# Input loads of an eight-core transformer kernel issued in another order, more of them in flight

## The chip, the cores and the metric

The kernel runs on the eight NeuronCores of one Trainium2 chip. Each core takes one of eight sequences (112 tokens of 256 features) and does the whole computation for it; the weights are the same for all. The cores exchange nothing. The metric is the device time of one execution in microseconds (us), that of the slowest core. Core numbers 0 to 3 lie on one die, 4 to 7 on the other.

## What is computed

Four blocks in a row, each added to the running x with a gate. The part that matters here:

```python
x = x + tanh(g_xattn[0]) * attention(layernorm(x), ctx, w_qkv, w_proj, b_proj)   # 16 heads, 375 + 112 keys
x = x + tanh(g_ffn[0]) * experts(layernorm(x), gate_w, e_win, e_vin, e_wout, ws_in, vs_in, ws_out)
    # 16 experts of 128 hidden units, the best 4 of a token weighted, and one shared block of 256
x = x + tanh(g_xattn[1]) * depool(rmsnorm(layernorm(x)) @ W_in.T + b_in, ctx * rms * g_init)
x = x + tanh(g_ffn[1]) * bitlinear(gelu(bitlinear(layernorm(x), W1, b1)), W2, b2)
    # bitlinear: W is divided by the mean of its absolute values, rounded and clipped to -1, 0, 1
```

## The kernel before

Every engine has its program written out by hand; semaphores tie them together. An engine runs its list in order, so an instruction that waits holds back all that stands behind it.

**Stages.** TensorE (PE) first does attention (to about 33 us), then the expert block as nine pairs b = 0 to 8 (eight pairs of experts, and the shared block as the ninth). A pair is `up(b)`, eight matrix products over the x of all tokens, and `down(b)`, two products over what comes out. They are interleaved: up(0), gates, up(1), down(0), up(2), down(1), and so on (L731 to L755). Between up(b) and down(b), ScalarE (ACT) applies silu to one half (`silu_of`, L474, L479) and VectorE (DVE) multiplies it with the other half into hT (`hidden`, L916, L921); down(b) waits for hT. VectorE adds what down(b) gives to x (`add_on`, L934, L943), and ranks the gates between hidden(0) and add_on(0) (L956 to L969). After pair 8 comes a serial tail: W_in, the quantised layer W1, gelu, the quantised layer W2, output.

**ScalarE's other work.** It takes the absolute sums of w1 and w2, each in two halves of 512 KB (`weights_abs`, L453, L457), and later rounds them. Where they stand in its list is fixed:

```python
for half in range(2):
    weights_abs(0, half)          # w1: each waits for its half, in_w1[half]
silu_of(0)
...                               # tanh of the gates
for b in range(1, NB):
    silu_of(b)
    if b <= 2:
        weights_abs(1, b - 1)     # w2: waits for in_w2[b - 1]
```

So both halves of w1 must have come before silu of pair 0, the first half of w2 before silu of pair 2, and the second before silu of pair 3.

**Loads.** SyncE (SP) issues nearly all loads on one queue, in the order of L229 to L283. There are some forty loads; a wait in this list is on an earlier load and so limits how many are in flight. For each pair there are two loads, `ups(b)` (512 KB, semaphore in_ffn[b]) and `downs(b)` (256 KB, in_down[b]), both into the tile ffn_sb. Everything has its own place in memory, so a load never waits for a buffer. The tile names of the profile leave numbers out: w_sb is w1_sb or w2_sb, cst_sb is cst_sb or cst2_sb.

`rows` holds four vectors, sent to all 112 partitions: b_in (R_BIN), b2 of the last layer (R_B2), g_init (R_GI) and b1 (R_B1), 784 KB in all. VectorE reads g_init at L994 (after hidden(2)), b_in at L1002, b2 at L1015 (in pass b = 6 of its loop, ahead of add_on(5) and hidden(7)), b1 in the tail (L1055).

Of the kernel before, what the change touches and what calls it, by code (L numbers as in the profile page):

```python
# [24 lines left out]
T, D = 112, 256  # L25
# [9 lines left out]
NB = (NE + 2) // 2  # L35
H4 = 4 * D
# [28 lines left out]
R_BIN, R_B2, R_GI, R_B1, R_N = 0, D, 2 * D, 3 * D, 3 * D + H4  # L65


def build_program():
# [24 lines left out]
    with ExitStack() as stack:  # L93
# [8 lines left out]
        def bank(i):  # L102
# [90 lines left out]
        in_x, in_cst, in_cst2, in_wv, in_v, in_proj, in_win, in_rows, in_lens, in_pat, in_gate = (  # L193
            sem("in_" + n) for n in "x cst cst2 wv v proj win rows lens pat gate".split())
# [33 lines left out]
        def _(sp):  # L228
# [4 lines left out]
            sp.dma_start(wv[:, :, :], wv_in).then_inc(in_wv, 16)  # L233
            sp.dma_start(lens[0:T, :], lens_in.broadcast_to([T, S])).then_inc(in_lens, 16)
            sp.dma_start(vraw[:, :, :], vctx).then_inc(in_v, 16)
            sp.dma_start(patches[0:T, :], patches_in).then_inc(in_pat, 16)
            sp.dma_start(cst2[:, :], cst2_in).then_inc(in_cst2, 16)
# [20 lines left out]
            ups(1)
            sp.wait_ge(in_win, 16)
            downs(1)  # L260
            sp.wait_ge(in_rows, 16)
            ups(2)
# [17 lines left out]
            for b in range(5, NB):  # L280
                sp.wait_ge(in_ffn[b - 2], 16)
                ups(b)
                downs(b)  # L283
# [515 lines left out]
        def _(dve):  # L799
# [177 lines left out]
            for b in range(2, NB + 1):  # L977
# [190 lines left out]
```

## Time and profile before

| | |
|---|---|
| time, median of 3 runs (lowest to highest) | 82.19 us (81.78 to 83.85) |
| the profiled execution's own time | 81.83 us |
| spans of its eight cores, first to last instruction | 78.9 to 79.9 us |
| PE busy | 86% of the span |
| VectorE, ScalarE, GpSimd busy | 62%, 46%, 23% |
| bytes moved | 13.15 MB, a mean of 165 GB/s over the span |
| granted clock of TensorE | 1.0 of its higher level on seven cores, 0.994 on core 3 |

The page is that of core 1 (span 79.7 us). A span leaves out what lies before the first and after the last instruction: 81.83 less 79.9, or 1.9 us. Busy shares are averages over stages that differ much; what a stage waits for is read in the waits, the chain and the timeline of that stage. Times below are from the span's start of the core that is named.

### The profile page before, as it was taken

To read this page: it belongs to the slowest core of one execution; us is meant where nothing else is said; L and a number is where in the kernel's file an instruction comes from. 1 tells how busy PE (TensorE), PEld (TensorE's weight loads), DVE (VectorE), ACT (ScalarE), POOL (GpSimd) and SP (SyncE) were. 2 spreads that over 40 slices of the span, in tenths; PEclk is the share of its full clock that TensorE was granted. 3 is DMA by queue.
4 is the path that set the end of the run, shared out by engine and by line. 5 is a ranking of instruction groups with operands and counts; after the bars stand their busy time and mean duration, and the time that the engine had idled before them with its cause. 6 is when DMAs were issued, how large, how long until landed. Compare 5 with 4: busy or idle time off the path is not lost.

```text
span 79.7 us, 1931 instructions; the slowest of 8 cores (78.9 to 79.9 us)
## 1 busy us (share of the span) xinstructions
PE 68.5 (86%) x613; PEld 49.2 (62%) x613; DVE 49.4 (62%) x125; ACT 36.8 (46%) x68; POOL 18.0 (23%) x42
## 2 busy tenths in 40 slices
PE   0995899979999889768899999999999989699650
PEld 0322753367788666426799998899999535253430
DVE  3134248967794048453878698817895677599750
ACT  0710114056827841792535536936794822524720
POOL 5136799002109921542000000000000003300000
PEclk9999999999999999999999999999999999999999
DMA  0879899976989699897199999989400000000002
GB/s 0 164 177 297 232 290 187 239 151 47 225 279 279 173 304 286 212 310 230 68 283 218 308 285 301 238 338 228 183 4 0 0 0 0 0 8 0 0 0 58
DMA packets 5387, 13.15 MB, mean 165 GB/s; under 512 B 785, under 2 KB 1634, under 8 KB 5378
## 3 DMA queue, kind: packets, MB, share of 16 engines
q1 hardware_dynamic: 5090, 12.71, 60.0%
q10 hardware_dynamic: 288, 0.33, 1.6%
q8 instruction: 5, 0.08, 0.4%
q14 instruction: 4, 0.03, 0.2%
HBM read 12.92 MB, written 0.11 MB: 163 GB/s over the span
## 4 chain that ended last, share of the span: by engine, by line
PE 57%; DVE 19%; issue 9%; POOL 5%; DMA 4%; ACT 2%; DVEq 1%; POOLq 0%; ACTq 0%
PE banks L714 20%; PE banks L725 10%; PE banks L547 5%; DVE nm L829 4%; DMA xs<-x 4%; PE banks L589 3%; PE banks L562 2%; PE banks L530 2%; PE banks L582 2%; POOL ends L352 2%; PE banks L578 2%; POOL ends L353 2%; PE banks L786 1%; PE banks L766 1%; PE banks L571 1%
## 5 line engine op out<-in xcount | busy, mean ns | idle before, releaser
L589 PE MATMUL banks<-onesb 128*128 128x512 bf16 x51 | 15.0, 423 | 2.0 <-POOL keys L307 1.9
L714 PE MATMUL banks<-xT,ffn_sb 128*128 128x112 f32 x128 | 15.7, 276 | 0.0
L714 PEld LDWEIGHTS banks<-xT,ffn_sb 128*128 128x128 f32 x128 | 15.3, 192 | 0.3
L829 DVE TENSOR_REDUCE nm<-banks 112x2 f32<-112x974 f32 x8 | 9.3, 1170 | 2.3 <-PE banks L547 2.2
L404 ACT ACTIVATE probsT<-banks 125x896 f32<-125x896 f32 x8 | 7.1, 917 | 7.3 <-PE banks L562 7.3
L589 PEld LDWEIGHTS banks<-onesb 128*128 128x128 bf16 x51 | 5.2, 106 | 7.9 <-issue 5.0
L725 PE MATMUL banks<-ffn_sb,hT 128*112 128x256 f32 x36 | 9.4, 383 | 0.2 <-issue 0.2
L943 DVE SCALAR_TENSOR_TENSOR xs<-banks,gsg,xs 112x256 f32<-112x256 f32 x16 | 7.7, 480 | 1.0 <-PE banks L725 0.2
L547 PE MATMUL banks<-keys,queries 32*112 32x487 f32 x32 | 7.3, 604 | 0.4 <-DVE queries L855 0.4
L380 POOL TENSOR_TENSOR rs<-rsum,cst_sb 112x1 f32<-112x1 f32 x1 | 0.6, 605 | 29.4 <-DVE u L1026 29.4
L562 PE MATMUL banks<-shifted,turned_keys 32*125 32x112 f32 x128 | 7.0, 277 | 0.0
L479 ACT ACTIVATE silu<-banks 128x224 f32<-128x224 f32 x8 | 2.9, 357 | 8.4 <-PE banks L714 8.4
L725 PEld LDWEIGHTS banks<-ffn_sb,hT 128*112 128x112 f32 x36 | 5.7, 177 | 1.5 <-issue 0.8
L562 PEld LDWEIGHTS banks<-shifted,turned_keys 32*125 32x125 f32 x128 | 6.2, 183 | 0.3 <-issue 0.2
L846 DVE RECIPROCAL inverse<-banks 128x112 f32<-128x112 f32 x4 | 3.4, 858 | 4.2 <-PE banks L578 4.1
L471 ACT ACTIVATE w_sb<-w_sb,magic,wsc 128x1024 f32<-128x1024 f32 x4 | 4.9, 1235 | 0.6 <-DVE wsc L930 0.6
L921 DVE TENSOR_TENSOR hT<-banks,silu 128x224 f32<-128x224 f32 x8 | 3.1, 385 | 3.4 <-ACT silu L479 3.1
L394 ACT ACT_TABLE_LOAD x3 | 3.8, 1283 | 2.1 <-POOL keys L307 2.0
L571 PE MATMUL banks<-probsT,vst 125*32 125x112 f32 (+1 forms) x128 | 4.1, 263 | 0.1
L571 PEld LDWEIGHTS banks<-probsT,vst 125*32 125x32 f32 (+1 forms) x128 | 2.9, 110 | 0.6 <-issue 0.2
L547 PEld LDWEIGHTS banks<-keys,queries 32*112 32x112 f32 x32 | 2.0, 170 | 1.9 <-issue 1.7
L457 ACT ACTIVATE w1q<-w_sb 128x1024 bf16<-128x1024 f32 x2 | 2.1, 1048 | 2.4 <-DMA w_sb<-w 2.4
(170 smaller groups left out, 101.7 us busy)
## 6 DMA issues: line engine op xcount, KB each, us to landing
ffn_sb<-ffn SPq DMA_DIRECT2D x9, 512.0 KB, 5.3
ffn_sb<-ffn SPq DMA_DIRECT2D x9, 256.0 KB, 5.5
w_sb<-w SPq DMA_DIRECT2D x4, 512.0 KB, 7.8
rows_sb<-rows SPq DMA_DIRECT2D x1, 784.0 KB, 8.4
vraw<-vctx SPq DMA_DIRECT2D x1, 384.0 KB, 8.5
keys<-kctx SPq DMA_DIRECT2D x2, 187.5 KB, 5.8
win_sb<-win SPq DMA_DIRECT2D x1, 257.0 KB, 5.3
wqk_sb<-wqk ACTq DMA_DIRECT2D x1, 256.0 KB, 5.6
```

The costliest lines, as they stand in the source:

```text
L394: a.activation(warm[:, :], ones[:, 0:1], function)
L404: a.activation(probsT[0:CH, g, 2 * h:2 * h + 2, :], PS[0:CH, 4 + 2 * h:6 + 2 * h, 0:4 * T], ACT.Exp, scale=DH ** -0.5).then_inc(s["exp_act ...
L471: a.activation(w_[:, cols], w_[:, cols], ACT.Identity, bias=magic[:, :], scale=wsc[:, 1, k:k + 1])\
L547: last = mm(bank(j)[0:T, 0:KEYS], queries[strip, g, :], keys[strip, g % 2, 0:KEYS], start=True, stop=True)
L562: last = mm(bank(4 + j)[0:CH, c * T:(c + 1) * T], turned_keys[strip, g, c * CH:(c + 1) * CH], shifted[strip, g, :], start=True, stop=True)
L571: last = mm(bank(value_bank(g))[STRIP * j:STRIP * (j + 1), 0:T], vst[0:n_keys, c, g * GH + j, :], probsT[0:n_keys, g, j, c * T:(c + 1) * T ...
L589: mm(bank(to), onesb[:, 0:128], onesb[:, :], start=True, stop=True)
L714: last = mm(bank(b % 3)[:, i * T:(i + 1) * T], ffn[:, b, at:at + HID], from_[:, k * T:(k + 1) * T], start=k == 0, stop=k == 1)
L725: mine = mm(down_bank(b, e)[0:T, 0:D], hT[:, b % 2, e * T:(e + 1) * T], ffn[:, b, 1024 + e * D:1024 + (e + 1) * D], start=not shared or e ...
L829: v.tensor_reduce(nm[0:T, g, 2 * h:2 * h + 2, row], PS[0:T, 2 * h:2 * h + 2, 0:KEYS], AX.X, ALU.max, negate=True).then_inc(s["max_dve"], 1)
L846: v.reciprocal(inverse[:, g * T:(g + 1) * T], bank(value_bank(g))[:, T:2 * T]).then_inc(s["rec_dve"], 1)
L943: v.scalar_tensor_tensor(out=xs[0:T, :], in0=down_bank(b, e)[0:T, 0:D], scalar=weight, in1=xs[0:T, :], op0=ALU.mult, op1=ALU.add, accum_ou ...
```

## The change

The kernel's arithmetic is untouched. Loads are issued in another order and with other waits between them, and the vectors of `rows` are loaded in two parts.

- At the start, vraw goes ahead of lens. The wproj loads wait for in_wv also. The load of cst2 moves behind them.
- After that, ups and downs of pairs 0 to 3 are issued ahead of the halves of w1, and ups(4), downs(4) between the halves of w1; before, pairs 3 and up came after all of w1 and w2. The waits are placed so that a load is issued when the one four places ahead of it has landed, with a few exceptions. Before, a load or pair was issued at one, two or three landings' distance.
- The vectors are in the order b_in, g_init, b2, b1. The first two (224 KB) are loaded between downs(3) and w1, the last two (560 KB) at the very end, behind downs(8), with a new semaphore in_last. VectorE waits for it ahead of the b2 product in pass b = 6; the reads of b1 in the tail come later on the same engine.

```diff
-R_BIN, R_B2, R_GI, R_B1, R_N = 0, D, 2 * D, 3 * D, 3 * D + H4
+R_BIN, R_GI, R_B2, R_B1, R_N = 0, D, 2 * D, 3 * D, 3 * D + H4
...
             sp.dma_start(wv[:, :, :], wv_in).then_inc(in_wv, 16)
+            sp.dma_start(vraw[:, :, :], vctx).then_inc(in_v, 16)
             sp.dma_start(lens[0:T, :], lens_in.broadcast_to([T, S])).then_inc(in_lens, 16)
-            sp.dma_start(vraw[:, :, :], vctx).then_inc(in_v, 16)
             sp.dma_start(patches[0:T, :], patches_in).then_inc(in_pat, 16)
-            sp.dma_start(cst2[:, :], cst2_in).then_inc(in_cst2, 16)
+            sp.wait_ge(in_wv, 16)
             sp.wait_ge(s["wp_zero"], 1)
...
             sp.dma_start(wproj[DH:DH + 1, 0, :], bproj_in).then_inc(in_proj, 16)
+            sp.dma_start(cst2[:, :], cst2_in).then_inc(in_cst2, 16)
...
+            sp.wait_ge(in_ffn[2], 16)
+            sp.dma_start(rows[0:T, 0:R_B2], rows_in[:, 0:R_B2].broadcast_to([T, R_B2])).then_inc(in_rows, 16)
             sp.dma_start(w1[:, 0:H4], w1_in[:, 0:H4]).then_inc(in_w1[0], 16)
-            sp.wait_ge(in_ffn[2], 16)
+            sp.wait_ge(in_down[2], 16)
+            ups(4)
+            sp.wait_ge(in_ffn[3], 16)
+            downs(4)
+            sp.wait_ge(in_down[3], 16)
             sp.dma_start(w1[:, H4:], w1_in[:, H4:]).then_inc(in_w1[1], 16)
...
+            sp.wait_ge(in_ffn[7], 16)
+            sp.dma_start(rows[0:T, R_B2:], rows_in[:, R_B2:].broadcast_to([T, R_N - R_B2])).then_inc(in_last, 16)
             sp.wait_ge(s["y_dve"], 1)
...
                 if b == 6:
+                    dve.wait_ge(in_last, 16)
                     v.tensor_scalar(u[0:T, :], rows[0:T, R_B2:R_B2 + D], tg[0:T, 3:4], None, ALU.mult)\
                         .then_inc(s["u_dve"], 1)
```

SyncE's queue from the load of the vectors on, before. An ffn load of 128x1024 is an ups, one of 128x512 a downs; in_down_1 is the semaphore of downs(1).

```order
L256 DMA rows_sb<-rows 112x1792 [waits in_ffn0]
L243 DMA ffn_sb<-ffn 128x1024 [waits in_down_0]
L246 DMA ffn_sb<-ffn 128x512 [waits in_win]
L243 DMA ffn_sb<-ffn 128x1024 [waits in_rows]
L246 DMA ffn_sb<-ffn 128x512 [waits in_ffn1]
L266 DMA w1_sb<-w1 128x1024 [waits in_down_1]
L268 DMA w1_sb<-w1 128x1024 [waits in_ffn2]
L270 DMA w2_sb<-w2 128x1024 [waits in_down_2]
L272 DMA w2_sb<-w2 128x1024 [waits in_w1_0]
L243 DMA ffn_sb<-ffn 128x1024 [waits in_w1_1]
```

Here w1's second half (L268) has pairs 0 to 2, the vectors and its own first half ahead of it. The same queue in the changed kernel, from ups(2) on:

```order
L245 DMA ffn_sb<-ffn 128x1024 [waits in_ffn0]
L248 DMA ffn_sb<-ffn 128x512 [waits in_down_0]
L245 DMA ffn_sb<-ffn 128x1024 [waits in_ffn1]
L248 DMA ffn_sb<-ffn 128x512 [waits in_down_1]
L269 DMA rows_sb<-rows 112x512 [waits in_ffn2]
L270 DMA w1_sb<-w1 128x1024
L245 DMA ffn_sb<-ffn 128x1024 [waits in_down_2]
L248 DMA ffn_sb<-ffn 128x512 [waits in_ffn3]
L276 DMA w1_sb<-w1 128x1024 [waits in_down_3]
L278 DMA w2_sb<-w2 128x1024 [waits in_w1_0]
L245 DMA ffn_sb<-ffn 128x1024 [waits in_ffn4]
```

W1's second half (L276) now has pairs 0 to 4 ahead of it, and less of the vectors.

VectorE in pass b = 6, before. The read of b2 is the product into u:

```order
L1011 TENSOR_SCALAR dep<-dep,tg 112x256 [waits step_dve]
L1012 TENSOR_SCALAR rs<-rsum,tg 112x1
L1015 TENSOR_SCALAR u<-rows_sb,tg 112x256
L943 SCALAR_TENSOR_TENSOR xs<-banks,gsg,xs 112x256 [waits down_pe,acc_dve] x2
L975 TENSOR_SCALAR w2q<-w2q 128x1024 [waits int_act]
L921 TENSOR_TENSOR hT<-banks,silu 128x224 [waits silu_act]
```

And the same place in the changed kernel:

```order
L1026 TENSOR_SCALAR dep<-dep,tg 112x256 [waits step_dve]
L1027 TENSOR_SCALAR rs<-rsum,tg 112x1
L1031 TENSOR_SCALAR u<-rows_sb,tg 112x256 [waits in_last]
L958 SCALAR_TENSOR_TENSOR xs<-banks,gsg,xs 112x256 [waits down_pe,acc_dve] x2
L990 TENSOR_SCALAR w2q<-w2q 128x1024 [waits int_act]
L936 TENSOR_TENSOR hT<-banks,silu 128x224 [waits silu_act]
```

Nothing moved here but one wait came in, with add_on(5), a clip and hidden(7) queued behind it.

## Rows read from the trace of the kernel before

**Rows 1.** Profile page, chain that ended last: shares of the span by engine.

```profile
PE 57%; DVE 19%; issue 9%; POOL 5%; DMA 4%; ACT 2%; DVEq 1%; POOLq 0%; ACTq 0%
```

**Rows 2.** Waits of core 1: who waited for whom, us in total, times, longest.

```profile
ACT w1q L457 <- DMA w_sb<-w: 2.4, 1, 2.4
```

**Rows 3.** Chain of core 1 in order of time: start us, us, what.

```profile
48.06 1.77 PE banks L714 x16
49.83 0.05 issue
49.88 1.09 PE banks L725 x4
...
61.53 0.87 PE banks L725 x4
```

**Rows 4.** Timeline of ScalarE, core 1: start us, us, engine, line, operation.

```profile
38.75 1.06 ACT L457 ACTIVATE w1q<-w_sb 128x1024 bf16<-128x1024 f32 x1 [2.35 <-DMA w_sb<-w]
...
39.81 0.37 ACT L479 ACTIVATE silu<-pre 128x224 f32<-128x224 f32 x1
...
44.96 1.05 ACT L457 ACTIVATE w2q<-w_sb 128x1024 bf16<-128x1024 f32 x1
```

**Rows 5.** The same silu on core 3, timeline of ScalarE.

```profile
39.76 0.39 ACT L479 ACTIVATE silu<-pre 128x224 f32<-128x224 f32 x1 [2.15 <-DVE pre L906]
```

**Rows 6.** Timeline of VectorE, core 1.

```profile
41.00 0.17 DVE L958 TENSOR_SCALAR gth<-gth 112x16 f32<-112x16 f32 x1
...
49.25 0.38 DVE L921 TENSOR_TENSOR hT<-banks,silu 128x224 f32<-128x224 f32 x1
...
58.15 0.34 DVE L1015 TENSOR_SCALAR u<-rows_sb,tg 112x256 f32<-112x256 f32 x1
...
59.72 0.38 DVE L921 TENSOR_TENSOR hT<-banks,silu 128x224 f32<-128x224 f32 x1
```

**Rows 7.** Profile page, loads: KB each, median us from issue to landing.

```profile
ffn_sb<-ffn SPq DMA_DIRECT2D x9, 512.0 KB, 5.3
ffn_sb<-ffn SPq DMA_DIRECT2D x9, 256.0 KB, 5.5
w_sb<-w SPq DMA_DIRECT2D x4, 512.0 KB, 7.8
rows_sb<-rows SPq DMA_DIRECT2D x1, 784.0 KB, 8.4
```

**Rows 8.** L272 (second half of w2) on core 1: its issue, and its landing.

```profile
L272 SPq DMA_DIRECT2D w_sb<-w x1: 328/328/328, 33.4 to 33.4; - x1
DMA to landing us min/median/max: 7.8/7.8/7.8
```

**Rows 9.** The same load on core 4.

```profile
L272 SPq DMA_DIRECT2D w_sb<-w x1: 328/328/328, 30.9 to 30.9; - x1
DMA to landing us min/median/max: 6.3/6.3/6.3
```

**Rows 10.** Windows, core 1: busy by engine; last three are PEclk, DMA share, GB/s.

```profile
16.00:20.00 4.00, 3.45 (x63) 2.75 (x57) 2.79 (x5) 2.42 (x5) 0.50 (x2) 1.00 0.72 100
...
24.00:28.00 4.00, 3.61 (x98) 2.98 (x86) 1.03 (x2) 3.13 (x5) 3.67 (x4) 1.00 0.81 226
28.00:32.00 4.00, 3.71 (x46) 2.61 (x46) 2.71 (x4) 1.17 (x6) 0.74 (x3) 1.00 1.04 291
...
36.00:40.00 4.00, 3.38 (x28) 3.05 (x28) 2.14 (x7) 1.65 (x5) 0.44 (x2) 1.00 0.54 155
```

**Rows 11.** Windows, core 0.

```profile
24.00:28.00 4.00, 3.51 (x94) 2.88 (x82) 0.94 (x2) 3.13 (x6) 3.68 (x4) 1.00 0.65 175
```

**Rows 12.** Core 1, ffn_sb from 53 to 54 us: ups(8), downs(8), with landings.

```profile
L243 SPq DMA_DIRECT2D ffn_sb<-ffn x1: 328/328/328, 53.0 to 53.0; - x1
L246 SPq DMA_DIRECT2D ffn_sb<-ffn x1: 431/431/431, 53.4 to 53.4; - x1
...
DMA to landing us min/median/max: 4.0/4.1/4.3
```

More of the change, by code:

```diff
@@ L191, in build_program @@
         hqT = sb("hqT", [128, 8 * T], BF16)
-        in_x, in_cst, in_cst2, in_wv, in_v, in_proj, in_win, in_rows, in_lens, in_pat, in_gate = (
-            sem("in_" + n) for n in "x cst cst2 wv v proj win rows lens pat gate".split())
+        in_x, in_cst, in_cst2, in_wv, in_v, in_proj, in_win, in_rows, in_last, in_lens, in_pat, in_gate = (
+            sem("in_" + n) for n in "x cst cst2 wv v proj win rows last lens pat gate".split())
         in_qk, in_k = ([sem(f"in_{n}{i}") for i in range(2)] for n in ("qk", "k"))
@@ L249, in _ @@
             ups(0)
-            sp.wait_ge(in_cst2, 16)
+            sp.wait_ge(in_pat, 16)
+            sp.dma_start(gate[:, :, :], gate_in).then_inc(in_gate, 16)
             downs(0)
             sp.wait_ge(in_proj, 80)
-            sp.dma_start(gate[:, :, :], gate_in).then_inc(in_gate, 16)
+            ups(1)
+            sp.wait_ge(in_cst2, 16)
+            downs(1)
             sp.dma_start(win[:, :], win_in).then_inc(in_win, 16)
             sp.wait_ge(in_ffn[0], 16)
-            sp.dma_start(rows[0:T, :], rows_in.broadcast_to([T, R_N])).then_inc(in_rows, 16)
+            ups(2)
@@ L257, in _ @@
             sp.wait_ge(in_down[0], 16)
[L258 to L262, printed above, removed]
+            downs(2)
             sp.wait_ge(in_ffn[1], 16)
-            downs(2)
+            ups(3)
             sp.wait_ge(in_down[1], 16)
+            downs(3)
+            sp.wait_ge(in_ffn[2], 16)
+            sp.dma_start(rows[0:T, 0:R_B2], rows_in[:, 0:R_B2].broadcast_to([T, R_B2])).then_inc(in_rows, 16)
             sp.dma_start(w1[:, 0:H4], w1_in[:, 0:H4]).then_inc(in_w1[0], 16)
-            sp.wait_ge(in_ffn[2], 16)
+            sp.wait_ge(in_down[2], 16)
@@ L268, in _ @@
+            ups(4)
+            sp.wait_ge(in_ffn[3], 16)
+            downs(4)
+            sp.wait_ge(in_down[3], 16)
             sp.dma_start(w1[:, H4:], w1_in[:, H4:]).then_inc(in_w1[1], 16)
-            sp.wait_ge(in_down[2], 16)
+            sp.wait_ge(in_w1[0], 16)
             sp.dma_start(w2[:, 0:H4], w2_in[:, 0:H4]).then_inc(in_w2[0], 16)
-            sp.wait_ge(in_w1[0], 16)
+            sp.wait_ge(in_ffn[4], 16)
+            ups(5)
+            sp.wait_ge(in_down[4], 16)
+            downs(5)
@@ L272, in _ @@
+            sp.wait_ge(in_w1[1], 16)
             sp.dma_start(w2[:, H4:], w2_in[:, H4:]).then_inc(in_w2[1], 16)
-            sp.wait_ge(in_w1[1], 16)
-            ups(3)
-            downs(3)
             sp.wait_ge(in_w2[0], 16)
-            ups(4)
-            downs(4)
-            sp.wait_ge(in_w2[1], 16)
[L280 to L283, printed above, removed]
+            ups(6)
+            sp.wait_ge(in_ffn[5], 16)
@@ L284, in _ @@
+            downs(6)
+            sp.wait_ge(in_down[5], 16)
+            ups(7)
+            sp.wait_ge(in_w2[1], 16)
+            downs(7)
+            sp.wait_ge(in_ffn[6], 16)
+            ups(8)
+            sp.wait_ge(in_down[6], 16)
+            downs(8)
+            sp.wait_ge(in_ffn[7], 16)
+            sp.dma_start(rows[0:T, R_B2:], rows_in[:, R_B2:].broadcast_to([T, R_N - R_B2])).then_inc(in_last, 16)
             sp.wait_ge(s["y_dve"], 1)
@@ L1134 @@
     rows = np.concatenate([np.asarray(v).reshape(-1) for v in
-                           (L1_xattn_b_in, L1_ffn_b2, np.asarray(L1_xattn_g_init)[:D], L1_ffn_b1)]).reshape(1, -1)
+                           (L1_xattn_b_in, np.asarray(L1_xattn_g_init)[:D], L1_ffn_b2, L1_ffn_b1)]).reshape(1, -1)
     cst = np.zeros((128, C_N), np.float32)
```

## Prediction

> **What bounds the kernel now.** I read the chain that ended last first, for what the time is made of. PE carries 57% of it, VectorE 19%, and DMA only 4% [rows 1]; that DMA share is the wait for x at the very start, which the change leaves where it is. Then I read the waits, core by core, for engines held by a load. On seven cores nothing after 15 us waits for one. On core 1 there is a single such wait: ScalarE stood 2.4 us before the second half of w1 [rows 2]. So the loads are nearly hidden, and a better order can give back almost nothing; the question is whether the new order makes something late.
>
> The place that is nearest to being late is the one that core 1 shows. The second half of w1 landed at 38.7 us there, ScalarE took its absolute sum at 38.75, and silu(0), queued behind it, began at 39.81 [rows 4]. On core 3, whose w1 came in time, silu(0) began at 39.76 [rows 5]; core 3 runs 0.17 us behind core 1 through this stretch (xT at 38.59 there, 38.42 here), so silu(0) of core 1 was 39.81 - (39.76 - 0.17) = 0.22 us late. Behind silu(0) VectorE has an unbroken string: hT(0), the ranks of the gates from 41.00, add_on, the first work on the vectors, up to hT(3), which ends at 49.25 + 0.38 = 49.63 [rows 6]. PE ends up(3) at 48.06 + 1.77 = 49.83, and takes down(3) at 49.88, 0.25 after hT(3) and 0.05 after it was free [rows 3]. So on core 1 VectorE's string has just become the later of the two. **A landing of w1's second half at 38.7 us is the limit; each microsecond beyond it is a microsecond of PE**, since from down(3) to pair 8 PE has no gap in which to make it up (the chain is PE alone, down(7) at 61.53 included [rows 3]).
>
> **The change, part by part.** Sizes: an ups 512 KB, a downs 256, a half of w1 or w2 512, the vectors 784 in one [rows 7], win 257, gate 16; the first part of the vectors is 512 of 1792 columns, 224 KB. What is loaded ahead of ups(0) is the same 2602 KB in both kernels. From there on, up to and with the second half of w1:
> - before: pairs 0 to 2 (3 x 768), gate and win 273, vectors 784, w1 1024, in all 4385 KB;
> - after: pairs 0 to 4 (5 x 768), gate and win 273, vectors 224, w1 1024, in all 5361 KB.
>
> The loads of one queue land in order, so w1's second half lands about when the 5361st KB did before. Before, 4385 + 1024 = 5409 KB were through when the second half of w2 had landed: 33.4 + 7.8 = 41.2 us on core 1, the latest [rows 8], 30.9 + 6.3 = 37.2 on core 4, the earliest [rows 9]; the other six lie between, at 38.6 to 40.4. The 48 KB less are 0.2 us. **Unchanged speed of the loads thus gives a landing at 41.0 us on core 1, 2.3 us over the limit**, and some 1.3 on two more cores (40.2 and 40.4 us before). That is the upper bound of the cost.
>
> Against it stands what more loads in flight bring. Before, the queue runs thin in places: on core 1 the 16 DMA engines were busy for a share of 0.72 from 16 to 20 us and 0.81 from 24 to 28 (SyncE waits there for the vectors before it issues ups(2), and for downs(1) before w1) [rows 10]; core 0 has 0.65 at the latter place [rows 11]. Where the share is full, 28 to 32 us, 291 GB/s move [rows 10]. In the changed kernel three loads are left in flight whenever one lands, so these two gaps should close: (0.28 + 0.19) x 4 = 1.9 us if all of the missing share comes back, 0 if the transfers land no sooner because one slow engine of the 16 sets each landing. From 36 to 40 us core 1 has a share of 0.54 with three loads already issued [rows 10]; depth was no help there. I take 1.5 us, nearer the full gain, because the gaps at 24 to 28 us stand on every core and follow from SyncE's own waits. So 41.0 - 1.5 = 39.5 us, 0.8 over the limit, on a core that loads as slowly as core 1. For the others it is 40.4 - 0.2 - 1.5 = 38.7 and less: no cost. The time is that of the slowest core, so **0.8 us** is the cost.
>
> The Trainium skill, page "DMA: Bandwidth & Descriptors", section on queues, rings and completion order, states that each DMA engine takes the descriptors of a ring in order. The trace agrees where I can see it: w1's second half was issued at 30.8 on core 1, the next load 0.6 us later, and they landed at 38.7 and 40.0.
>
> Edits that cost nothing:
> - w2's first half stands at 5361 + 512 = 5873 KB, between ups(3) (5921) and what precedes it before, which landed at 43.4 us on core 1; silu(2) could begin at 44.7, and a sum of 1.1 us (38.75 to 39.81 [rows 4]) before it fits if the half is there by 43.6. Its second half is at 7153 KB, between downs(4) and ups(5) of before (6945 and 7457 KB; 47.2 and 49.3 on core 1), less the 1.5 us: 46.5. ScalarE took it at 44.96 [rows 4]; 1.5 us later it is still done by 47.6, and hT(3), whose silu is behind it, begins at 49.25 [rows 6].
> - Pairs 3 to 8 come sooner than they did, but were never waited for: no gain. The latest were ups(8) and downs(8) on core 1, at 53.0 + 4.0 and 53.4 + 4.3 = 57.7 [rows 12]; PE wanted them after 59.6.
> - The last part of the vectors: all bytes are through at 57.7 or sooner, as before, but it is issued only when ups(7) has landed (8433 KB in; ups(6), at 8225, landed at 53.0). VectorE reads it at 58.15, and hT(7), queued behind the wait, is done at 60.10 and used by PE at 61.36 [rows 3, 6]. With 0.25 for the signal that leaves 1.0 us: it costs only beyond 59.2.
> - vraw, lens, wproj, cst2 at the start: used at 12.9 (vraw, by GpSimd, ahead of need), 22.7, 30.1 and 28.5 us. In each of these they land by 17. Nothing.
> - One issue more on SyncE, 0.33 us, on an engine that waits for landings most of the time.
>
> **Sum.** The profiled execution took 81.83 us, 1.9 of it outside the span; 81.83 + 0.8 = **82.6 us**. The median of the runs, 82.19, is 0.36 above that execution; part of it may be the very same wait falling worse in another execution, so I add nothing for it.
>
> **Rivals.**
> - *Depth pays in full, nothing is late.* For it: the share of 0.65 to 0.81 in every core's 24 to 28 us. Against: core 1 at 36 to 40. A gain of 2.3 us or more in the landing decides it. Time: 81.8 us, "the same". The skill's same page, section "Specifications", gives a limit near 358 GB/s of HBM per core; as an estimate by it, 5361 KB (5.5 MB) after ups(0)'s issue at 12.5 us take 15.3 us, w1 is there at 28 us, and the time is 81.8 too. The trace does not agree: no 4 us stretch of any core moves over 333 GB/s.
> - *Depth pays nothing.* Each landing is set by the slowest of the 16 DMA engines, which is never idle and only gets more company. Then 41.0 - 38.7 = 2.3 us on core 1: 84.1 us, slower. The wide spread of landings between cores (37.2 to 41.2) speaks for it, the thin places against it.
> - *The last vectors are late.* In place of w1, VectorE waits in pass 6: a landing of 9.1 us, the longest that a load took, after 52 us would be 61.1, which is 1.9 over 59.2: 83.7 us. Against it: at the end of the queue nothing competes, and before, the last two loads took 4.0 and 4.3 us [rows 12].
> - *Faster.* Executions that were not profiled reach 83.85. If pairs 6 to 8 were what came late there (core 1 had ups(6) at 53.0 for a use at 54.3), the new order, which has them some 2 us sooner, would cure it. It takes back at most 82.19 - 81.78 = 0.4 us from the median: 81.8, not beyond the 2%. More than 2% would be below 80.55, and no row shows 1.3 us of waiting for a load to remove, but for the x at the start.
>
> **Chances.** Some cost between 0.2 and 1.6 us from w1: 0.47. No cost, or a little gain: 0.35. Cost of the full 2 us: 0.13. Late vectors: 0.03. Truly faster: 0.02. What a measurement of this kernel can tell from no change is about 2%, or 1.6 us. Slower by more than that takes the third case, most of the fourth and a sliver of the first: 0.16. Faster: 0.03. Same: 0.81. The range of 8 in 10 runs from the no-cost case, 81.6, to the no-gain case, 84.1.
>
> **What would show it.** In the profile after, ScalarE's first absolute sums of w1 (L472) end their idle time on a DMA on several cores, the later one starting at 39 to 40 us on the slowest core; silu(0) starts 1.1 us after it, and down(0) or down(3) of PE shows a gap as long as the landing is beyond 38.7. The DMA share from 16 to 28 us is near 1. If L472 waits for nothing, depth has paid in full; if it starts at 41, it has paid nothing. A wait of L1031 for rows is the third rival. I am wrong altogether if the time falls below 81.6, or if PE waits for an ffn load.

## The result: 82.78 us, and the profile after

The changed kernel took 82.78 us (median of 20 runs, 81.77 to 86.68) where the kernel before took 81.98 beside it (20 runs, 81.55 to 89.45). The ratio of the comparison is 1.0082, with a 95% interval of 1.0055 to 1.0109: slower by 0.8%, which is within the 2%. All ratios here leave out executions more than 1.5% above the fastest of their kernel, or with one die slowed down at a lower granted clock. The forecast was 82.6.

The profiled execution took 82.86 us; its spans are 79.7 to 81.6 us. First, as in [rows 1], the page (of core 3), with its span and the chain that ended last, by engine and by line.

```profile
span 81.6 us, 1938 instructions; the slowest of 8 cores (79.7 to 81.6 us)
...
DMA 38%; PE 28%; DVE 11%; SPq 9%; issue 8%; ACT 2%; DVEq 1%; ACTq 0%
DMA ffn_sb<-ffn 15%; DMA w_sb<-w 13%; PE banks L729 11%; DMA wv_sb<-wv 9%; PE banks L740 9%; SPq L245 3%; DVE xs L958 2%; SPq L240 2%; DVE hT L936 1%; PE banks L801 1%; PE banks L781 1%; ACT h L518 1%; PE banks L808 1%; PE banks L604 1%; DV
```

DMA has risen from 4% of the chain to 38%. This doesn't mean that 38% of the time is lost to loads: once one load is waited for, the chain runs back through it and through all those issued one after another ahead of it. The size of the wait is in the waits. Core 3, and then core 0 (engine, line, whom it waited for: us in total, times, longest), which answer to [rows 2]:

```profile
ACT w1q L472 <- DMA w_sb<-w: 3.6, 1, 3.6
```

```profile
ACT w1q L472 <- DMA w_sb<-w: 2.7, 1, 2.7
...
ACT w2q L472 <- DMA w_sb<-w: 1.7, 1, 1.7
```

Cores 7 and 5 wait 2.1 and 1.5 us at the same line, the other four not at all. The timeline of ScalarE on core 3, against [rows 4]:

```profile
40.31 1.06 ACT L472 ACTIVATE w1q<-w_sb 128x1024 bf16<-128x1024 f32 x1 [3.59 <-DMA w_sb<-w]
...
41.37 0.37 ACT L494 ACTIVATE silu<-pre 128x224 f32<-128x224 f32 x1
```

and the timeline of PE there (L729 is ups, L740 downs):

```profile
39.77 2.02 PE L729 MATMUL banks<-xT,ffn_sb 128*128 128x112 f32 x16
42.45 1.09 PE L740 MATMUL banks<-ffn_sb,hT 128*112 128x256 f32 x4 [0.66 <-DVE hT L936]
```

The sum of w1's second half begins at 40.31, silu(0) 1.06 after it, and down(0) finds PE idle for 0.66 us. From the start of up(0) to that of down(0) it is 5.60 us on core 3, and 4.78 on a core without the wait. PE waits a second time at down(3), at the end of VectorE's string behind silu(0):

```profile
51.44 1.09 PE L740 MATMUL banks<-ffn_sb,hT 128*112 128x256 f32 x4 [0.26 <-DVE hT L936]
```

When L276, the second half of w1, landed, on the latest core (3) and the earliest (6):

```profile
L276 SPq DMA_DIRECT2D w_sb<-w x1: 1414/1414/1414, 29.6 to 29.6; - x1
...
DMA to landing us min/median/max: 10.6/10.6/10.6
```

```profile
L276 SPq DMA_DIRECT2D w_sb<-w x1: 353/353/353, 27.5 to 27.5; - x1
...
DMA to landing us min/median/max: 7.5/7.5/7.5
```

That is 40.2 and, unrounded, 34.9; the eight cores are at 38.7, 35.8, 37.0, 40.2, 36.3, 37.7, 34.9 and 39.1, a mean of 37.5. Windows of core 1, against [rows 10] (the last three columns are the granted clock, the DMA share, GB/s):

```profile
16.00:20.00 4.00, 3.45 (x59) 2.75 (x57) 2.92 (x4) 2.60 (x5) 0.69 (x2) 1.00 1.01 266
20.00:24.00 4.00, 3.89 (x102) 3.21 (x100) 3.37 (x6) 2.12 (x3) 0.31 (x2) 1.00 0.98 309
24.00:28.00 4.00, 3.48 (x90) 2.85 (x82) 0.91 (x2) 3.10 (x6) 3.59 (x4) 1.00 1.00 220
...
36.00:40.00 4.00, 3.37 (x29) 3.17 (x29) 2.02 (x7) 1.78 (x6) 0.32 (x1) 1.00 0.96 342
```

On core 1 the thin places are closed: 1.01 where there was 0.72, 1.00 where there was 0.81, 0.96 where there was 0.54. Over all cores the mean share from 24 to 28 us rose from 0.80 to 0.96. But on the core where w1 landed last, core 3, a thin place follows, which was at 0.99 before:

```profile
28.00:32.00 4.00, 3.39 (x45) 2.48 (x46) 2.40 (x4) 1.37 (x6) 0.99 (x3) 1.00 0.72 106
```

The forecast steps show, but two things don't fit. The longest span of an execution rose by more than 0.8 us: its mean over the executions compared is 81.33 us after, and 79.84 to 80.23 before (on three chips). And what lies outside it, the time less the longest span, fell from 1.84 to 1.89 us to 1.28. So 1.1 to 1.5 us more stand inside the spans, and 0.6 less outside.

A part of this has only changed sides. The timeline has the store of the result on core 1 as follows, before (span 79.7 us) and after (span 79.9 us):

```profile
77.60 0.35 SPq L285 DMA_DIRECT2D out<-xs  x1
```

```profile
77.47 0.35 SPq L300 DMA_DIRECT2D out<-xs  x1
```

From the issue of the store to the end of the span it is 2.14 to 2.20 us before and 2.38 to 2.44 after, on all eight cores, though the store lands as fast, in 1.8 to 1.9 us. The 0.25 us more stand behind all of the kernel's work. Counted from the store's issue to the end of the device time, what follows has fallen by 0.3 us only, from 4.0 to 3.7.

Part of the surplus stands at 22 to 24 us, long before w1. The chain through core 7 there, and through core 1 (start us, us, what; L586 values, L577 shifted scores, L593 denominators):

```profile
21.25 0.98 PE banks L586 x32
22.23 1.06 PE banks L577 x29
23.29 0.43 issue
23.71 0.47 PE banks L577 x3
24.18 0.24 PE banks L569
24.43 0.91 PE banks L586 x32
25.34 0.41 PE banks L593 x2
```

```profile
21.31 0.98 PE banks L586 x32
22.29 1.13 PE banks L577 x32
23.42 0.24 PE banks L569
23.67 0.91 PE banks L586 x32
24.57 0.41 PE banks L593 x2
```

On core 7 PE stops for 0.43 us after 29 matmuls of a row of 32, in the midst of its own stream and with no semaphore behind it ("issue"), and the last three take longer than usual: 4.09 us to L593 against 3.26. In the timeline, before, this stretch is 3.13 us on all eight cores; after, it is 3.13, 3.19, 3.74, 3.20, 4.01, 3.13, 3.74 and 4.02.

### The profile page after: what moved, and what is told of

It is laid out like the page before. It is cut to its first block, busy times and chain, and to the rows that moved or that the text cites. A ratio compares the mean times of both kernels' runs of the same rounds, so it can differ in the third digit from the quotient of the medians.

```text
span 81.6 us, 1938 instructions; the slowest of 8 cores (79.7 to 81.6 us)
## 1 busy us (share of the span) xinstructions
PE 69.1 (85%) x613; PEld 49.4 (61%) x613; DVE 49.6 (61%) x125; ACT 36.9 (45%) x68; POOL 18.0 (22%) x42
## 4 chain that ended last, share of the span: by engine, by line
DMA 38%; PE 28%; DVE 11%; SPq 9%; issue 8%; ACT 2%; DVEq 1%; ACTq 0%
DMA ffn_sb<-ffn 15%; DMA w_sb<-w 13%; PE banks L729 11%; DMA wv_sb<-wv 9%; PE banks L740 9%; SPq L245 3%; DVE xs L958 2%; SPq L240 2%; DVE hT L936 1%; PE banks L801 1%; PE banks L781 1%; ACT h L518 1%; PE banks L808 1%; PE banks L604 1%; DVE h L1071 1%
## 5 line engine op out<-in xcount | busy, mean ns | idle before, releaser
L729 PE MATMUL banks<-xT,ffn_sb 128*128 128x112 f32 x128 | 15.7, 276 | 0.0
L729 PEld LDWEIGHTS banks<-xT,ffn_sb 128*128 128x128 f32 x128 | 15.3, 192 | 0.3
L740 PE MATMUL banks<-ffn_sb,hT 128*112 128x256 f32 x36 | 9.5, 386 | 1.1 <-DVE hT L936 0.9
L740 PEld LDWEIGHTS banks<-ffn_sb,hT 128*112 128x112 f32 x36 | 5.7, 177 | 2.6 <-issue 1.9
L577 PE MATMUL banks<-shifted,turned_keys 32*125 32x112 f32 x128 | 7.0, 277 | 0.0
L577 PEld LDWEIGHTS banks<-shifted,turned_keys 32*125 32x125 f32 x128 | 6.2, 183 | 0.3 <-issue 0.2
L586 PE MATMUL banks<-probsT,vst 125*32 125x112 f32 (+1 forms) x128 | 4.1, 263 | 0.0
L586 PEld LDWEIGHTS banks<-probsT,vst 125*32 125x32 f32 (+1 forms) x128 | 2.9, 109 | 0.6 <-issue 0.2
```

The costliest lines, as they stand in the source:

```text
L577: last = mm(bank(4 + j)[0:CH, c * T:(c + 1) * T], turned_keys[strip, g, c * CH:(c + 1) * CH], shifted[strip, g, :], start=True, stop=True)
L586: last = mm(bank(value_bank(g))[STRIP * j:STRIP * (j + 1), 0:T], vst[0:n_keys, c, g * GH + j, :], probsT[0:n_keys, g, j, c * T:(c + 1) * T ...
L729: last = mm(bank(b % 3)[:, i * T:(i + 1) * T], ffn[:, b, at:at + HID], from_[:, k * T:(k + 1) * T], start=k == 0, stop=k == 1)
L740: mine = mm(down_bank(b, e)[0:T, 0:D], hT[:, b % 2, e * T:(e + 1) * T], ffn[:, b, 1024 + e * D:1024 + (e + 1) * D], start=not shared or e ...
```

## The experiments

Theory A is the prediction's: the cost is w1's second half, late for ScalarE, with silu(0) queued behind it. Rival B is the stop of PE at 23 us. Rival C is the place outside the spans. Ratios are to the kernel before on the same chip, with 95% intervals.

### Is it w1?

**e1_w1_ahead_of_pair4**: the second half of w1 directly behind its first.

```diff
+            sp.dma_start(w1[:, H4:], w1_in[:, H4:]).then_inc(in_w1[1], 16)
+            sp.wait_ge(in_ffn[3], 16)
             ups(4)
-            sp.wait_ge(in_ffn[3], 16)
+            sp.wait_ge(in_down[3], 16)
             downs(4)
-            sp.wait_ge(in_down[3], 16)
-            sp.dma_start(w1[:, H4:], w1_in[:, H4:]).then_inc(in_w1[1], 16)
```

> The changed kernel, but w1's second half is issued right behind its first, ahead of ups(4) and downs(4); still four loads in flight. 4593 KB are then through when it lands, in place of 5361. Theory A (the whole cost of the change is silu(0) behind w1's second half): it lands 768 KB sooner, about 2.5 us, so at 38 us or before on every core; no wait of ScalarE for w_sb that delays silu(0); ratio to the kernel before 1.000 (0.997 to 1.003). Theory B (a second cost: PE runs out of instructions at about 23 us, because the load of its next block of instructions, at 16.5 to 18 us before, comes at 20 to 21.5 us in the changed kernel): that load stays late, PE stands 0.4 us ahead of the last products of scores_t(2) on several cores, and the ratio is 1.003 to 1.006.

Measured: 81.68 us beside 81.78; 0.9994 (0.9966 to 1.0022). It landed at 31.5 to 36.8, and ScalarE's waits for it are gone but for one of 0.2 us. A holds. Its size is the difference of the two ratios, 1.0082 - 0.9994 = 0.9% or 0.7 us, give or take 0.3 by their intervals. The longest span is 80.38 us on the mean, still 0.53 above that of the kernel before on the same chip (79.85): the stops at 23 us are still there (a stretch of up to 4.02), and so are the 0.25 us behind the store and an outside of 1.29.

**e2_sum_behind_silu**: the loads as changed; ScalarE takes the sum of w1's second half behind silu(0) and the tanh of the gates.

```diff
-            for half in range(2):
-                weights_abs(0, half)
+            weights_abs(0, 0)
             silu_of(0)
...
             a.activation(gth[0:T, :], bank(6)[0:T, 0:NE], ACT.Tanh, scale=0.5).then_inc(s["th_act"], 1)
+            weights_abs(0, 1)
```

> The changed kernel with all of its loads as they are; only ScalarE's list is changed: the absolute sum of w1's second half moves from ahead of silu(0) to behind the tanh of the gates. Theory A: w1's second half still lands at 35 to 40.5 us, but nothing that PE needs before 42.2 us is behind it; ratio 1.000 (0.997 to 1.003). Theory B: ratio 1.003 to 1.006, spans of a few cores longer by 0.4 to 0.8 us from 23 us on.

Measured: 81.89 us; 1.0017 (0.9984 to 1.0049). W1's second half landed at 34.1 to 40.6, on the latest cores as late as in the changed kernel, yet down(0) is on time on all eight, also where the landing was at 40.6 and 40.5. So the landing itself doesn't cost; what is queued behind it does.

### What brings the loads forward?

**e3_before_four_deep**: the order of before, but up to four loads in flight.

```diff
-            sp.wait_ge(in_win, 16)
+            sp.wait_ge(in_gate, 16)
             downs(1)
-            sp.wait_ge(in_rows, 16)
+            sp.wait_ge(in_win, 16)
             ups(2)
-            sp.wait_ge(in_ffn[1], 16)
+            sp.wait_ge(in_rows, 16)
             downs(2)
...
```

> The kernel before, its loads in its own order, but from downs(1) on each is issued when the load four places ahead has landed (before: two or three places). Theory A: w1's second half lands 1 to 2 us sooner than before, nothing waits, ratio 1.000. Theory B: if it is the greater number of loads in flight that delays the load of instructions, it comes after 19 us here too, PE stands short at 23 us on some cores, ratio 1.002 to 1.006; if it is the order (what is in flight from 15 to 20 us), it comes at 16.5 to 18 as before and the ratio is 1.000.

Measured: 81.75 us; 0.9986 (0.9951 to 1.0021). W2's second half landed at 37.5 us on the mean, before at 39.4: 1.9 us sooner, of no use to a kernel that hardly waits for loads. PE's stretch is 3.13 on all cores.

**e4_after_three_deep**: the changed order, each issue from ups(2) on one landing later.

```diff
-            sp.wait_ge(in_ffn[0], 16)
-            ups(2)
             sp.wait_ge(in_down[0], 16)
-            downs(2)
+            ups(2)
             sp.wait_ge(in_ffn[1], 16)
-            ups(3)
+            downs(2)
...
```

> The changed kernel, its loads in its own order, but from ups(2) on each is issued when the one three places ahead has landed. Prices depth by itself. If depth brought the 1.5 us that my sum took, w1's second half lands at 39 to 41 us on the slower cores and the ratio rises to 1.018 to 1.030 (2 to 2.3 us over the kernel before). If depth brings nothing, the ratio stays at 1.008. Theory B: with fewer loads in flight the load of instructions comes sooner than 20 us, and the stop of PE at 23 us is gone; by B alone the ratio would fall below 1.008.

Measured: 83.30 us; 1.0137 (1.0077 to 1.0196). W1's second half landed at 34.9 to 39.6, a mean of 37.6 beside 37.5, 37.0 and 36.2 with four in flight (the changed kernel, e2 and e12). Up to there the fourth load brings little or nothing; later it does. Waits of core 2:

```profile
ACT w2q L472 <- DMA w_sb<-w: 4.4, 2, 3.2
ACT w1q L472 <- DMA w_sb<-w: 2.6, 1, 2.6
...
DVE u L1031 <- DMA rows_sb<-rows: 1.4, 1, 1.4
```

W2's second half came at 48.1 there, and the last vectors at 59.6 (59.2 on core 7, with a wait of 1.2): the third rival of the prediction, in a kernel where the queue is slow enough for it.

### Where does PE's stop come from?

The first of five packets of q8, the queue of instructions, lies in this part of the program. Before, it starts at 16.8 to 18.3 us; after, at 20.1 to 21.9. Queues of core 7 in the half microsecond that holds it (packets, MB, share of 16 engines), before (17.0 to 17.5) and after (21.0 to 21.5):

```profile
q8 instruction: 1, 0.02, 19.9%
```

```profile
q8 instruction: 1, 0.02, 11.3%
```

**e5_start_alone**: the kernel before with the edits at the start alone (vraw ahead of lens, the wait on in_wv, cst2 last).

```diff
+            sp.wait_ge(in_wv, 16)
             sp.wait_ge(s["wp_zero"], 1)
...
-            sp.dma_start(cst2[:, :], cst2_in).then_inc(in_cst2, 16)
...
             sp.dma_start(wproj[DH:DH + 1, 0, :], bproj_in).then_inc(in_proj, 16)
+            sp.dma_start(cst2[:, :], cst2_in).then_inc(in_cst2, 16)
```

> The kernel before with only the edits at its start: vraw ahead of lens, the wproj loads behind in_wv, cst2 behind them; all later loads as before. Theory A says these cost nothing: ratio 1.000 (0.997 to 1.003). For theory B it tells where the late load of instructions comes from: if from the start, it comes at 20 us or later here; if from ups(1), downs(1) and win being issued at 14 to 16 us, it stays at 16.5 to 18.

Measured: 82.41 us beside 82.30; 0.9971 (0.9936 to 1.0006). The packet is at 16.5 to 19.2 us, the stretch 3.13 on all cores. The start costs nothing, as predicted, and it isn't the cause. It isn't free for the queue, though: w1's second half landed at 37.0 on the mean, where the kernel before has 35.2 (one execution of each, on different chips).

**e6_fewer_early_sum_behind**: e2's order on ScalarE, and ups(1) and downs(1) issued only when ups(0) and downs(0) have landed.

```diff
             sp.wait_ge(in_proj, 80)
-            ups(1)
-            sp.wait_ge(in_cst2, 16)
-            downs(1)
             sp.dma_start(win[:, :], win_in).then_inc(in_win, 16)
             sp.wait_ge(in_ffn[0], 16)
-            ups(2)
+            ups(1)
             sp.wait_ge(in_down[0], 16)
-            downs(2)
+            downs(1)
...
```

> The kernel of the run with the absolute sum behind silu(0), with ups(1) and downs(1) issued only when ups(0) and downs(0) have landed, so about 770 KB less are in flight at 15 to 17 us; from ups(2) on as in the changed kernel. Theory B: the load of instructions comes at 18 us or before, and the delay of 0.4 to 0.9 us between the products of values(0) and the first denominators, which 3 to 5 of 8 cores show in the changed kernel, is gone on all; ratio up to 0.003 below that of the run it starts from (1.0017), so 0.998 to 1.002. If the load of instructions still comes after 19.5 us, the bytes in flight are not its cause.

Measured: 82.99 us beside 82.30; 1.0090 (1.0045 to 1.0134). The packet is at 18.2 to 20.2 us, where e2 has 19.7 to 21.1, and the stretch 3.13 on all eight cores: pair 1, issued at 14 to 16 us, was what delayed it. But the ratio missed its forecast: every later load comes later too. W1's second half landed at 40.0 on the mean, 2.5 us behind the changed kernel, and w2's second half as late as 48.6. Waits of core 4:

```profile
ACT w2q L472 <- DMA w_sb<-w: 3.1, 1, 3.1
ACT w1q L472 <- DMA w_sb<-w: 2.1, 2, 1.3
```

One stop was traded for another; on cores 1 and 4 PE itself stood 0.8 and 0.4 us for the sum of w1, which it needs behind down(0). It also says what brings the loads forward in the changed kernel: not the fourth load (e4), but pair 1 at 14 to 16 us.

**e10_w1_early_fewer_early**: pair 1 late as in e6, w1's second half early as in e1.

```diff
...
+            sp.wait_ge(in_ffn[3], 16)
             sp.dma_start(w1[:, H4:], w1_in[:, H4:]).then_inc(in_w1[1], 16)
+            sp.wait_ge(in_down[3], 16)
+            ups(4)
...
```

> The kernel with w1 ahead of pair 4, with ups(1) and downs(1) issued only when ups(0) and downs(0) have landed. Theory B: PE's load of instructions comes at 18 to 19.5 us, not 20 to 21.5, the 0.3 to 0.9 us ahead of the first denominators is gone on every core, and the longest span falls from 80.4 (mean of its executions) to 79.9. With 1.28 outside the span that is 81.2: ratio 0.993 to 0.995. If theory B is wrong, spans stay at 80.4 and the ratio at 0.999. w1's second half at 36 to 38.5, no wait for it that costs.

Measured: 82.31 us beside 81.68; 1.0049 (1.0010 to 1.0088): a miss. The stretch is 3.13 everywhere (packet at 17.4 to 19.5) and w1 is in time, but w2's second half landed at 43.5 to 48.3 and the last vectors at 54.7 to 59.6. Waits of core 2:

```profile
DVE u L1031 <- DMA rows_sb<-rows: 2.1, 1, 2.1
...
ACT w2q L472 <- DMA w_sb<-w: 1.7, 1, 1.7
```

Four more cores wait 0.8 to 1.3 us for the vectors. On core 2 the wait reaches PE, at down(7):

```profile
62.23 1.09 PE L740 MATMUL banks<-ffn_sb,hT 128*112 128x256 f32 x4 [0.98 <-DVE hT L936]
```

### How steep is the cost of a late w1, and what is the split worth?

**e7_w1_behind_pair5**: w1's second half one pair later.

```diff
             sp.wait_ge(in_down[3], 16)
-            sp.dma_start(w1[:, H4:], w1_in[:, H4:]).then_inc(in_w1[1], 16)
+            ups(5)
             sp.wait_ge(in_w1[0], 16)
+            downs(5)
+            sp.wait_ge(in_ffn[4], 16)
+            sp.dma_start(w1[:, H4:], w1_in[:, H4:]).then_inc(in_w1[1], 16)
...
```

> The changed kernel with w1's second half one pair further back, behind ups(5) and downs(5): 6129 KB are through when it lands, 768 more, 2.6 to 3 us later (41 to 43 us on the slower cores). Theory A, in which each microsecond beyond 38.7 costs one: ratio 1.008 + 0.034, or 1.035 to 1.045. If the limit were soft (ScalarE's wait made good later), it stays below 1.02.

Measured: 88.36 us beside 82.30 (a ratio of the medians of 1.07, without an interval). A miss, and far from it. W1's second half landed at 38.3 to 43.3. On core 0, the latest, PE stood for 4.05 us ahead of down(0) (windows: us, then busy PE, PEld, DVE, ACT, POOL; granted clock, DMA share, GB/s):

```profile
42.00:44.00 2.00, 0.00 (x0) 0.00 (x0) 0.00 (x0) 0.66 (x1) 0.00 (x0) 1.00 0.96 186
44.00:46.00 2.00, 0.52 (x2) 0.44 (x3) 0.95 (x5) 1.09 (x5) 0.00 (x0) 0.88 0.95 350
46.00:48.00 2.00, 2.00 (x9) 1.66 (x7) 1.62 (x5) 1.15 (x2) 0.00 (x0) 0.50 0.98 269
48.00:50.00 2.00, 2.00 (x11) 2.00 (x11) 1.50 (x7) 0.00 (x0) 0.00 (x0) 0.50 0.92 342
50.00:52.00 2.00, 2.00 (x10) 1.88 (x10) 0.69 (x2) 0.17 (x1) 0.00 (x0) 0.50 0.92 287
52.00:54.00 2.00, 2.00 (x16) 1.82 (x14) 1.60 (x6) 1.23 (x3) 0.00 (x0) 0.91 0.79 270
```

After that stand the granted clock is 0.50, its lower level (1.2 GHz), from 46 to 52 us, and PE gets through 9 to 11 matmuls in 2 us, where core 3 of the same run, at 1.00, gets through 16 to 20 between 44 and 48. Core 0's span is 87.5 us; core 3, with a landing at 40.7, has 82.2 and a clock of 1.00 throughout.

**e8_vectors_whole**: the changed kernel with the vectors in one load, in the place of their first part.

```diff
-            sp.dma_start(rows[0:T, 0:R_B2], rows_in[:, 0:R_B2].broadcast_to([T, R_B2])).then_inc(in_rows, 16)
+            sp.dma_start(rows[0:T, :], rows_in.broadcast_to([T, R_N])).then_inc(in_rows, 16)
...
-            sp.wait_ge(in_ffn[7], 16)
-            sp.dma_start(rows[0:T, R_B2:], rows_in[:, R_B2:].broadcast_to([T, R_N - R_B2])).then_inc(in_last, 16)
```

> The changed kernel with the vectors loaded whole (784 KB) where their first part was; no last part, and no wait for it. w1's second half lands 560 KB later: about 2.1 us. Theory A: ratio 1.008 + 0.026, or 1.025 to 1.04: the split is what kept the change cheap. If the split matters by the wait for its last part, the ratio is 1.008 or less.

Measured: 85.55 us beside 82.30; 1.0305 (1.0242 to 1.0368), as forecast, but from three of its seven executions; by the medians of all it is 1.04. W1's second half landed at 36.6 to 41.9. In the profiled execution (86.63 us) cores 5 and 6 show the fall of the clock again; windows of core 5, where w1 landed at 41.4:

```profile
40.00:42.00 2.00, 1.16 (x11) 0.98 (x9) 0.00 (x0) 0.56 (x1) 0.00 (x0) 1.00 0.75 248
42.00:44.00 2.00, 0.42 (x1) 0.45 (x2) 0.86 (x5) 2.00 (x6) 0.00 (x0) 0.88 0.87 302
44.00:46.00 2.00, 2.00 (x8) 1.55 (x6) 1.62 (x5) 0.22 (x2) 0.00 (x0) 0.50 1.10 323
...
50.00:52.00 2.00, 2.00 (x15) 1.83 (x14) 1.45 (x5) 1.38 (x3) 0.00 (x0) 0.91 0.74 227
```

**e9_split_alone**: the kernel before, with the vectors split and their last part loaded at the end, and nothing else.

```diff
-            sp.dma_start(rows[0:T, :], rows_in.broadcast_to([T, R_N])).then_inc(in_rows, 16)
+            sp.dma_start(rows[0:T, 0:R_B2], rows_in[:, 0:R_B2].broadcast_to([T, R_B2])).then_inc(in_rows, 16)
...
+            sp.wait_ge(in_ffn[7], 16)
+            sp.dma_start(rows[0:T, R_B2:], rows_in[:, R_B2:].broadcast_to([T, R_N - R_B2])).then_inc(in_last, 16)
```

> The kernel before with one edit of the change alone: the vectors in two loads, 224 KB where the whole stood, 560 KB at the end, and VectorE's wait for them. Theory A: w1's second half has 560 KB less ahead of it and lands about 2 us sooner; nothing waited for it, so the ratio is 1.000. There is a third quantity: time less the longest span was 1.88 us on average in the kernel before, 1.57 with its loads four deep, and 1.28 in all variants of the changed kernel but the one without the split (1.55). If the split is what lowers it, it is 1.3 here, and with spans as before (79.9) the time falls to 81.2: ratio 0.993. If not, it stays at 1.55 to 1.9.

Measured: 81.45 us beside 81.68; 0.9955 (0.9930 to 0.9981). No core waits for w1, w2, a pair or the vectors; w1's second half landed at 30.3 to 33.5. The one part of the change that takes bytes out of the way is worth 0.4%, or 0.3 us, by itself. A little under half of that stands in the longest span (79.71 beside 79.84), the rest outside the spans (1.72 beside 1.89), and no run shows the cause of the latter.

### A version that beats both?

**e11_w1_ahead_of_pair3**: pair 1 late as in e6; both halves of w1 ahead of pair 3, both of w2 ahead of ups(5).

```diff
             sp.wait_ge(in_down[1], 16)
             sp.dma_start(w1[:, 0:H4], w1_in[:, 0:H4]).then_inc(in_w1[0], 16)
+            sp.wait_ge(in_ffn[2], 16)
+            sp.dma_start(w1[:, H4:], w1_in[:, H4:]).then_inc(in_w1[1], 16)
             sp.wait_ge(in_down[2], 16)
+            ups(3)
...
```

> A version meant to be faster than both: as the one before in this batch, and w1 ahead of pair 3 (3825 KB through at its landing, 34 to 37 us), w2's halves behind pairs 3 and 4 (5105 and 6385 KB; 40 and 44.5 us). No load is late by theory A, none of PE's instructions by theory B: longest span 79.9, ratio 0.992 to 0.996. If w2's second half lands beyond 46, up to 0.5 us are lost again.

Measured: 81.42 us beside 81.68; 0.9961 (0.9932 to 0.9991), within its forecast. W1's second half landed at 29.6 to 34.2, w2's at 39.0 to 45.1; no core waits for any of them, and the stretch of PE is 3.13 on all eight. With e9 it is the fastest version here, but the gain over the kernel before is 0.3 us, and it doesn't come from the loads: the longest span is 0.32 us longer than that of the kernel before (80.16 and 79.84), nearly all of it behind the store, and what lies outside is 0.6 shorter.

**e12_changed_again**: the changed kernel, unchanged, beside e9 to e11.

> The changed kernel itself once more, on the same chip as the three others, to compare spans and the time outside them: ratio 1.008, longest span 81.3 on average, time less longest span 1.28; w1's second half at 39 to 40.5 us on the latest core, PE's load of instructions at 20 to 21.5.

Measured: 82.46 us beside 81.68, a ratio of the medians of 1.0095; that of the comparison is 1.0029 (0.9991 to 1.0067), nearer to 1 than the first. W1's second half landed at 33.1 to 39.7; core 0 is the one that waits here:

```profile
ACT w1q L472 <- DMA w_sb<-w: 3.7, 1, 3.7
```

Its up(0) to down(0) took 5.71 us, and its span is the longest, 81.3. Which core is late, and by how much, changes from execution to execution, so the loss is a fraction of a per cent, and it is not the same each time. Two of the twelve executions, which the ratio doesn't count, took 86.2 and 86.9 us, with one core at 84.9 and 85.6 us and a mean granted clock of 0.94 and 0.93. The kernel before has such executions too (one core at 85.9 us and 0.94, beside e1), and no trace of one was kept, so they can't be laid to w1.

## Why the prediction was right, and where it was not

**The limit of 38.7 us, and one for one beyond it: right.** Core 3 runs about 0.3 us behind the core of [rows 4], so its limit is 39.0, and a landing at 40.2 should cost 1.2 us. Its down(0) was 0.82 us late and the rest to the end of the pairs 0.46: 1.28. E1 takes the late landing away and e2 what is queued behind it; both remove the cost. The traces also show the slope. On 17 cores (of the changed kernel, e4, e7, e8 and e12) down(0) was late, by 0.31 to 4.22 us, and on each of them by the same sum within 0.01: the landing less the start of up(1), plus 0.37. In e2 and e6, where silu(0) isn't behind the sum, down(0) was on time even with the landing 2.3 us after the start of up(1).

What the rule leaves out is the clock. On core 0 of e7 the landing was 4.6 us beyond 38.7 and down(0) 4.22 us late, as by the rule; but from there to the end of down(8) the pairs took 25.8 us, 3.3 more than before, with the granted clock at 0.50 from 46 to 52 us, and the span grew by some 7.5 us. The prediction's second rival stopped at 2.3 us and didn't ask for the clock.

**The ledger of KB: right, and closer than it can claim.** The second half of w2 had landed at 39.4 us on the mean before; 48 KB less are 0.2 us, so an unchanged speed would be 39.2. It was 37.5: a gain of 1.7 where 1.5 was taken. On the slowest core it was 40.2 (39.7 in e12) where 39.5 was forecast. But the same kernel has a mean of 36.2 in e12, so an agreement to 0.2 us is luck; one of 1.5 us is what the method shows.

**0.8 us for w1: right in size, and uncertain.** The profiled execution has 1.28 on its slowest core. Over all executions it is 0.7 us, from the ratios of the changed kernel and e1; the second comparison of the same kernel (e12) gives only 1.0029 - 0.9994, or 0.3 us. Landings move by more than a microsecond from one execution to the next, and only the slowest core of each counts.

**Why depth pays: right as to the thin places, wrong as to what fills them.** The prediction put the gain down to three loads left in flight whenever one lands. With one fewer from ups(2) on (e4) w1 came about as early, 37.6; with pair 1 held back it came 2.5 us later (e6 beside the changed kernel), or 2.1 (35.8 in e10, 33.7 in e1). The thin places close because pair 1 is issued at 14 to 16 us. The deeper queue matters after w1, for w2 and the last vectors (e4).

**The edits at no cost: right for the kernel as it was run.** W2's second half was there by 46.4 (46.5 forecast; core 0 waited 1.7 us for it, and silu(3) behind it still began at 47.59) and the last vectors by 56.9, where 59.2 was the limit. That limit was half a microsecond too late: on core 2 of e10 a landing at 59.6 made down(7) wait 0.98 us, which puts it at 58.6. The start alone costs nothing (e5). Pairs are never waited for.

**"1.9 us outside the span" carried over: wrong.** That term of the sum was 1.28 in the changed kernel. It is close to 1.3 in e1, e2, e4, e6, e7, e10, e11 and e12, 1.5 to 1.6 in e3 and e8, and 1.7 to 1.8 in e5 and e9, so neither the start nor the split alone makes it. Of the 0.6 us, 0.25 are found again inside the span, behind the store of the result: there it is 2.4 to 2.5 us to the span's end in just those kernels that have 1.3 outside, and 2.2 in all others. Counted from the store's issue the two together are 4.0 us before, 3.7 in the changed kernel, e3 and e8, and 3.9 in e5 and e9. What makes the difference of 0.3 stays open: no row of the profile lies outside the spans.

**A term was missing: PE's stop at 23 us.** E1 has no late w1, and yet a longest span 0.53 us above that of the kernel before, with a stop of up to 0.9 us at 23 us on five of its cores. Of the 0.53, 0.25 are those behind the store; the rest, about 0.3, is what the stop can have cost, since from the end of that stretch to up(0) it is 11.9 us on every core of e1, stop or not, and nothing makes it up. E11, which has no stop, is 0.32 above its own kernel before (80.16 and 79.84), and the 0.25 behind the store leave it 0.07.

**Slips in the reading.** The products of [rows 3] that end at 49.83 are those of up(4), behind which down(3) stands in PE's list, not of up(3). The DMA share from 24 to 28 us was 0.65 to 0.82 on six cores, but 0.87 and 0.93 on cores 6 and 5, so the thin place didn't stand on every core. The longest load was 9.98 us, at the start of core 1; 9.1 is the longest behind ups(0). None of these changes the sum.

So the change came out as 0.7 for w1, 0.3 for the stop, and 0.3 less from the store on: 0.7 us, as by the ratio, where the prediction had 0.8. The main term is right by its mechanism and, within its interval, by its size. That the total is as near is in part luck: two things of 0.3 us that the prediction didn't have cancel.

## What to carry to other kernels

Where loads are almost hidden, ask of each load that is moved back what is queued behind its reader; here moving one sum behind silu(0) was worth nearly as much as moving 512 KB forward, and taking bytes out of the busy part of the queue (the split) was the one edit of the change seen to win by itself, by 0.3 us. Add up the KB ahead of each load and read off when that count had landed in the kernel before: with 1.5 us taken off for the gaps that closed, that gave the mean landing within 0.2 us in one execution and 1.5 in another, and the latest within 0.7. Before two spans are compared, see that both end the same way: here 0.25 us of the difference lay behind the last work. And stop trusting "one for one" when TensorE would stand for long in its busiest part, since the clock may then multiply the loss.

## What the runs showed of the hardware

**Loads in flight delay the engines' own load of instructions.** The first packet of q8 starts at 16.8 to 18.3 us before and at 16.5 to 19.2 in e3, e5 and e9; with pair 1 held back (e6, e10, e11) at 17.4 to 20.2; in the changed kernel and e1 at 20.1 to 21.9. What tells the length of PE's stretch is how far PE has come by then. On the 112 cores of the fourteen traces:

| end of the packet, after the start of the stretch | cores | length of the stretch |
|---|---|---|
| before it | 71 | 3.13 us |
| 0 to 0.35 us | 17 | 3.13 to 3.20 |
| 0.40 to 0.68 | 8 | 3.46 or 3.47, once 3.74 |
| 0.72 to 1.08 | 10 | 3.74, twice 4.01 |
| 1.13 to 1.34 | 6 | 4.01 to 4.29 |

The later the packet, the longer the stretch, in kernels of either order. So PE very likely waits for what the packet brings; the trace ties no instruction to it, and that last step is inferred. The stop comes about 2 us after the packet's start.

The Trainium skill, "Runtime: NRT & Kernel Launch", section "Instruction fetch mechanics", says that an engine's sequencer fetches its program ahead by a DMA queue of its own, in blocks of 16 KiB, and that the cost of this is mostly hidden. The trace agrees on the size (each packet of q8 has 16384 bytes) and, before, on the cost; after, it is not hidden on four cores. The Trainium skill, "DMA: Bandwidth & Descriptors", section "Queues, rings and completion order", says that each DMA engine takes turns between the queues for which it has work, a packet at a time; no run here shows the turns.

**The speed of landing is hardly set by the count of loads in flight.** Three gave a mean of 37.6 us for w1, four 37.5, 37.0 and 36.2. No load of 512 KB in the changed kernel's critical part is fast: L276 took 7.5 to 10.6 us, with the DMA share at 0.72 to 1.04 in the stretches of 4 us from 28 to 40 us.

**A late load can cost more than its lateness.** PE stood for 4.05 us on core 0 of e7 and 2.41 on core 5 of e8, and the granted clock then read 0.50, its lower level, for 6 us; on core 6 of either PE stood for 1.81 and 1.73 us, and it read 0.50 for 2 us at least. On cores 3 and 7 of e7 PE stood for 1.54 us, in the changed kernel for 0.66 on core 3, and the clock stayed at 1.00.
